# Edge pass of a graph attention layer: two vector operands in PSUM, the turned one-hot on ScalarE, boundary rows spread over the steps

## The edit

- `IOTA_PS`: a copy of the row 0..127, and `WEIGHT_PS`: the weights of quarter 0, both in PSUM bank 4. The one-hots (L1498) read the first instead of `iota_w` in SBUF, and DVE's `scale` (L1507) the second instead of the ring's last columns. ACT writes `WEIGHT_PS` with one more Exp in `weigh`.
- `make_turned` moves from DVE to ACT, as relu(1 - |node - dst|) in two activations, behind the scales of quarter 2 and ahead of `weigh`.
- Only the tiles that hold edges are gathered: 499 instead of 504. For the others the score columns of the ring are set to -1e30 by a memset in the last step.
- Two mask buffers, so a step's masks are loaded one step earlier.
- The boundary work is spread: PE transposes two steps after the block's end, multiplies with `W_in` after three and with `W_agg` after four; ACT follows (`between`, ahead of `weigh`), SP stores after three and five; DVE's part stays whole.
- DVE's order: one-hots of quarter 1 go behind `scale`; in `begin`, one-hots of quarter 0 go ahead of `shift`.

```diff
+        IOTA_PS = PS[:, 4, 0:P]
+        WEIGHT_PS = PS[:, 4, 2 * P:2 * P + QT * H].rearrange("p (t h) -> p t h", h=H)
...
+        def real_of(s, q):
+            return max(0, min(QT, TILES - s * U - q * QT))
+        def ended(s, steps):
+            return CHUNK_END.index(s - steps) if s - steps in CHUNK_END else None
...
                 for s in range(SUBS):
                     step(s // G, s % G, last=(s == SUBS - 1))
-                    if s - 1 in CHUNK_END:
-                        part(CHUNK_END.index(s - 1))
-                part(NC - 1)
-                part(NC)
+                    behind(s)
+                finish()
...
-                            for u in range(q * QT, (q + 1) * QT):
+                            for u in range(q * QT, q * QT + real_of(s, q)):
...
+                def make_turned(i, j):
+                    act.wait_ge(s_db, num(i, j, 16, 16))
+                    act.wait_ge(s_er, num(i, j, 1, 1))
+                    act.activation(onehotT, dst_b, ACT.Abs, scale=-1.0, bias=nodeid[:, bass.ds(num(i, j, 1, 0), 1)]
+                                   ).then_inc(s_ab, 1)
+                    act.wait_ge(s_ab, num(i, j, 1, 1))
+                    act.activation(onehotT, onehotT, ACT.Relu, scale=-1.0, bias=1.0).then_inc(s_oT, 1)
...
                     act.wait_ge(s_bk, num(i, j, 1, 1))
+                    act.activation(WEIGHT_PS, by_head(BACK_PS)[:, :, 0:QT].rearrange("p h t -> p t h"), ACT.Exp)
                     act.activation(tiles, by_head(BACK_PS).rearrange("p h t -> p t h"), ACT.Exp).then_inc(s_ex, 1)
...
                     for half in range(2):
                         scale(i, j, 2, half)
+                    if inside(*far):
+                        make_turned(*far)
+                    if isinstance(i, int):
+                        between(i * G + j)
...
+                def between(s):
+                    if ended(s, 3) is not None:
+                        turned(ended(s, 3))
+                    if ended(s, 4) is not None:
+                        input_kept(ended(s, 4))
+                    if ended(s, 5) is not None:
+                        rows_kept(ended(s, 5))
...
+                def behind(s):
+                    if ended(s, 2) is not None:
+                        turn_rows(ended(s, 2))
+                    if ended(s, 3) is not None:
+                        input_rows(ended(s, 3))
+                    if ended(s, 4) is not None:
+                        next_rows(ended(s, 4))
+                def finish():
+                    part(NC - 1)
+                    part(NC)
...
-                        onehot[:, q * QT:(q + 1) * QT, :], iota_w[:, :].unsqueeze(1).to_broadcast([P, QT, P]),
+                        onehot[:, q * QT:(q + 1) * QT, :], IOTA_PS.unsqueeze(1).to_broadcast([P, QT, P]),
...
-                    dve.tensor_tensor(rows, rows, ring[:, tiles, F:FE].unsqueeze(3).to_broadcast([P, QT, H, D]), ALU.mult
+                    dve.tensor_tensor(rows, rows, WEIGHT_PS.unsqueeze(3).to_broadcast([P, QT, H, D]), ALU.mult
...
-                    if inside(*far):
-                        make_turned(*far)
                     if not last:
                         carry(*nxt)
                         onehots(*nxt, 0)
                         shift(*nxt, now=(i, j))
-                        onehots(*nxt, 1)
...
                     if not last:
                         scale(*nxt)
+                        onehots(*nxt, 1)
...
-                def load_masks(i, j):
-                    wait_past(sp, s_c4, num(i, j, 1, 0))
+                def load_masks(i, j, v, behind):
+                    wait_past(sp, s_c4, num(i, j, 1, 1 - behind))
```

More of the change, by code:

```diff
@@ L1080, in inside, with mask_slot, masks_past @@
             return not isinstance(i, int) or i * G + j < SUBS
+        def real_of(s, q):
+            return max(0, min(QT, TILES - s * U - q * QT))
+        s_mk = [sem(f"masks_loaded{v}") for v in range(2)]
+        def mask_slot(i, j):
+            return (i * G + j) % 2 if isinstance(i, int) else 0
+        def masks_past(i, j):
+            return (i * G + j) // 2 * 80 + 80 if isinstance(i, int) else num(i, j, 80, 80)
         X1_STEPS = 5
@@ L1201, in step @@
                 def step(i, j, last=False):
-                    nxt = after(i, j, 1)
+                    nxt, far = after(i, j, 1), ahead(i, j)
                     for half in range(2):
                         scale(i, j, 2, half)
-                    if not isinstance(i, int):
+                    if inside(*far):
+                        make_turned(*far)
+                    if isinstance(i, int):
+                        between(i * G + j)
+                    else:
                         for q in range(NQT):
@@ L1243, in part @@
                     if not first:
-                        rest(c - 1)
+                        input_kept(c - 1)
+                        rows_kept(c - 1)
+                def between(s):
[6 more added lines that the diff above has]
+                def behind(s):
+                    if ended(s, 1) is not None:
+                        root(ended(s, 1))
+                def finish():
+                    turned(NC - 2)
+                    input_kept(NC - 2)
+                    root(NC - 1)
+                    rows_kept(NC - 2)
+                    turned(NC - 1)
+                    input_kept(NC - 1)
+                    rows_kept(NC - 1)
                 def begin(dynamic):
@@ L1249, in begin @@
                             act.copy(idx_ring[:, q * QT:(q + 1) * QT], fidx_i[:, q * QT:(q + 1) * QT]).then_inc(s_ix, 1)
+                    for v in range(2 if dynamic else 3):
+                        make_turned(0, v)
                     weigh(0, 0)
@@ L1253, in begin @@
                         scale(0, 0, 1, half)
-                walk(act, step, part, begin)
+                walk(act, step, part, begin, behind, finish)
             @block.tensor
@@ L1364, in part, with input_rows @@
                     mm.then_inc(s_t2, 1)
+                def input_rows(d):
                     pe.wait_ge(s_ht, d + 1)
@@ L1391, in _ @@
                 pe.wait_ge(built.evicted, NREAL)
-                walk(pe, step, part, begin)
+                walk(pe, step, part, begin, behind, finish)
             @block.vector
@@ L1506, in scale @@
                     rows = ring[:, tiles, 0:F].rearrange("p u (h d) -> p u h d", h=H)
[L1507 removed]
+                    dve.tensor_tensor(rows, rows, WEIGHT_PS.unsqueeze(3).to_broadcast([P, QT, H, D]), ALU.mult
                                       ).then_inc(s_sd, 1)
                 def step(i, j, last=False):
[L1511 removed]
+                    nxt, then = after(i, j, 1), after(i, j, 2)
                     if not isinstance(i, int):
@@ L1565, in begin, with behind, finish @@
                     carry(0, 0, first=True)
+                    onehots(0, 0, 0)
                     shift(0, 0)
-                    onehots(0, 0, 0)
+                    scale(0, 0)
                     onehots(0, 0, 1)
-                    scale(0, 0)
-                walk(dve, step, part, begin)
+                def behind(s):
+                    if ended(s, 1) is not None:
+                        part(ended(s, 1))
+                def finish():
+                    part(NC - 1)
+                walk(dve, step, part, begin, behind, finish)
             @block.sync
@@ L1686, in _ @@
                         if s + 2 < SUBS:
-                            load_masks(*at(s + 2))
+                            load_masks(*at(s + 2), s % 2, 2)
                         store_group(i, j)
[L1689 to L1692, removed]
-                    load_h(NC - 1, 16 * (SUBS + G))
[L1694 to L1698, removed]
+                        if ended(s, 3) is not None:
+                            store_x1(ended(s, 3))
+                        if ended(s, 4) is not None:
+                            reload(ended(s, 4))
+                        if ended(s, 5) is not None:
+                            store_y(ended(s, 5))
+                    load_h(NC - 1, 16 * (SUBS + G))
+                    for c in range(NC - 2, NC):
+                        store_x1(c)
+                        store_y(c)
                     finished()
@@ L1717, in _ @@
                     finished()
-                    for s, per in ((s_mk, 16 * (H + 1)), (s_db, 16), (s_ew, 16)):
+                    for s, per in ((s_mk[0], 16 * (H + 1)), (s_db, 16), (s_ew, 16)):
                         sp.wait_ge(s, n * (G * per) + 2 * per)
```

91 lines of the change are left out of this document (54 added, 37 removed).

## The program it belongs to

```
feat_all = einsum('ni,rhid->rnhd', h, conv_weights)        # h = relu(layernorm(x))
el = sum(feat_all[type, src] * attn_l[type]);  er = sum(feat_all[type, dst] * attn_r[type])
e  = leaky_relu(el + er, 0.2)                              # one score per edge and head
ex = exp(e - segment_max(e, dst)[dst]);  alpha = ex / segment_sum(ex, dst)[dst]
x  = x + segment_sum(alpha * feat_all[type, src], dst) + h_bias
h  = relu(layernorm(x)) @ W_in + b_in
3 times: h = relu(segment_mean(h[src], dst) @ W_agg[l] + h @ W_self[l] + b_hid[l])
out = x + h @ W_out + b_out
```

## Baseline

| | |
|---|---|
| median of 3 runs | 2130.17 us (2130.0 to 2139.79) |
| profiled execution | 2133.06 us, its span 2131.2 us |
| POOL busy | 581.9 us (27%), 549 instructions |
| PE busy | 1807.6 us (85%) |
| DVE busy | 1121.5 us (53%) |
| ACT busy | 1018.7 us (48%) |
| first and last gather of the edge pass start | 536.81 and 1228.70 us |
| last phase's first load | 1313.92 us |

### One profiled run, no edit

How to read it: one execution, slowest core, us unless ns; L and a number is a source line. 1 busy time by engine, 2 the same in 40 slices (tenths; PEclk the granted TensorE clock), 3 DMA queues, 4 the chain that set the end, 5 groups by cost and what they waited for, 6 DMA issues and landing times. The chain is left out here.

```text
span 2131.2 us, 26122 instructions
## 1 busy us (share of the span) xinstructions
PE 1807.6 (85%) x7604; PEld 1253.3 (59%) x7605; DVE 1121.5 (53%) x3166; ACT 1018.7 (48%) x2372; POOL 581.9 (27%) x549
## 2 busy tenths in 40 slices
PE   1269999999577888888878854899989999999998
PEld 1054344444455666565655633677778777877777
DVE  4858788888465867677766652545452000311011
ACT  0035455555254556555564643444446454554442
POOL 2500000000777777777777700000000000000000
PEclk9669999999677778888787997999999999999999
DMA  4215555555655556565655523433324333363432
GB/s 125 80 14 169 164 191 184 196 195 202 177 135 142 153 146 173 141 173 140 175 163 140 146 70 128 130 104 119 104 66 137 111 111 118 92 210 122 137 122 61
DMA packets 285459, 291.32 MB, mean 137 GB/s; under 512 B 88753, under 2 KB 248182, under 8 KB 285046
## 3 DMA queue, kind: packets, MB, share of 16 engines
q1 hardware_dynamic: 235094, 186.23, 28.6%
q0 software_dynamic: 24192, 67.12, 12.4%
q10 hardware_dynamic: 26016, 36.15, 4.7%
HBM read 201.92 MB, written 87.48 MB: 136 GB/s over the span
## 5 line engine op out<-in xcount | busy, mean ns | idle before, releaser
L1125 POOL DMA_INDIRECT work<-feat_tab,fidx_i x504 | 538.4, 1068 | 589.8 <-issue 586.8
L2027 PE MATMUL PS<-a_pe,y_hi 128*128 128x512 f32 (+2 forms) x1440 | 555.7, 392 | 32.9 <-ACT a_pe L1924 32.9
L2027 PE MATMUL PS<-a_pe,y_lo 128*128 128x512 f32 (+2 forms) x1440 | 536.3, 379 | 0.0
L1924 ACT ACTIVATE a_pe<-a_in 128x1536 fp32r<-128x1536 f16 (+1 forms) x240 | 329.5, 1377 | 341.7 <-PE PS L2027 328.1
L2027 PEld LDWEIGHTS PS<-a_pe,y_hi 128*128 128x128 f32 (+1 forms) x1440 | 273.1, 190 | 102.5 <-ACT a_pe L1924 34.5
L1185 ACT ACTIVATE work<-work 128x64 f32<-128x64 f32 x1344 | 325.2, 332 | 0.0
L1330 PE MATMUL PS<-work,stg 128*128 128x260 f32 x1008 | 314.9, 467 | 3.9 <-ACT work L1185 2.3
L2027 PEld LDWEIGHTS PS<-a_pe,y_lo 128*128 128x128 f32 (+1 forms) x1440 | 273.6, 190 | 54.9 <-issue 6.7
L1330 PEld LDWEIGHTS PS<-work,stg 128*128 128x128 f32 x1008 | 223.1, 233 | 66.2 <-issue 23.8
L255 DVE TENSOR_SCALAR side<-iota_c,work 128x512 f16<-128x512 f16 x705 | 245.4, 348 | 0.0
L1270 PE MATMUL PS<-wbuf,hT 128*128 128x512 f32 x480 | 228.1, 598 | 0.0
(11 more groups left out here) (253 smaller groups left out, 1697.0 us busy)
## 6 DMA issues: line engine op xcount, KB each, us to landing
a_in<-a_tab SPq DMA_DIRECT2D x210, 384.0 KB, 3.3
feat_tab<-stg ACTq DMA_DIRECT2D x120, 260.0 KB, 2.1
a_tab<-side SPq DMA_DIRECT2D x235, 128.0 KB, 1.8
stg<-dst_tab SPq DMA_DIRECT2D x42, 384.0 KB, 3.9
work<-feat_tab,fidx_i POOLq DMA_INDIRECT x504, 3.1
h_tab<-outs SPq DMA_DIRECT2D x42, 130.0 KB, 2.2
h_tab<-outs SPq DMA_DIRECT2D x8, 520.0 KB, 4.1
stg<-h_tab SPq DMA_DIRECT2D x8, 520.0 KB, 4.1
```

What stands on the lines that cost most here:

```text
L1125: pool.indirect_dma_start(out=ring[:, s, 0:FE], out_offset=None, in_=feat_tab[:, :], in_offset=bass.IndirectOffsetOnAxis(ap=idx, axis=0)). ...
L1924: act.activation(a_pe[:, load % A_PE, :, 0:n], a_in[:, load % A_IN, :, 0:n], ACT.Copy).then_inc(s_conv, 1)
L2027: mm = pe.matmul(SUMS(ug, n)[:, f, :], y[0:rows_of, kb, f * P:(f + 1) * P], a_pe[0:rows_of, load % A_PE, kb % KB, 0:n], start=(kb == 0 and ...
```

## On the chip

The edit saved 2.8% of the run time.

The changed kernel takes 2074.47 us (2072.4 to 2078.08, 4 runs) against 2132.66 (2130.0 to 2139.79, 4 runs): ratio 0.9724, 95% interval 0.9694 to 0.9753, faster. On another chip the same kernel gave 2070.05 and 0.9698 (0.9673 to 0.9723). The forecast was 2060, in a range of 2050 to 2082. The profiled execution took 2072.4 us, its span is 2070.6, 60.6 less than before; 71.2 were forecast. One run of all that follow, 3625.33 us among those with the W_agg product of block 34 later, stands far from its five fellows (2063.14 to 2073.31) and is in no ratio.

The account below looks back on a forecast made before the run. POOL, issuing gathers back to back, bounds the edge pass. POOL saves 62.5 us, start +1, score(41) +0.7, tail -10.4: in all -71.2, giving 2060 us; own range 2052 to 2070, with ring waits 2050 to 2082 (8 in 10).

Parts of the forecast that it names:

- Bound and stretch: Edge pass: POOL issues gathers back to back; 61.6 us of stretch beside DVE instructions, of which 8 us should stay.
- PSUM costs nothing as a source: DVE's one-hots and scale: reading one operand from PSUM leaves their durations unchanged; bounds 0 and 2.6 us a step.
- Turned one-hot on ACT: Edge-pass step: two ACT instructions, 3.1 to 3.2 us, nearly fit ACT's 3.01 us wait; POOL loses 17.9 us of stretch.
- Pads: End of edge pass: 5 gathers fewer save 6.2 us; 0.7 is given back as the last score's lag becomes 4.9.
- the part on boundary rows: Boundary blocks: spreading their work counts 0 inside the pass, bounds -3 and +20; worth something only at the end.
- Tail: After the last score: two PE rounds instead of three, 56.5 us against 66.9, 10.4 saved, bounds 6 and 13.
- Ring waits: Rival, edge pass: lag behind a block's 10 us on DVE makes faster POOL await quarter sums; +20, 2080; chance 6%.

## Review

### Why the prediction was right, and where it was not

*Bound and stretch.* Right: POOL issued back to back, and 36.4 + 17.9 us of stretch belonged to DVE instructions. 5.5 us stayed (8 forecast), beside L1625 (2.8) and L1633 (2.0), the boundary instructions named. The operands' share is shown from both sides (28.7 us lost without them, 37.7 won with them alone).

*PSUM costs nothing as a source.* Right, 0.684 and 1.222 us.

*Turned one-hot on ACT.* 1.559 and 1.483 us, 3.04 us (3.1 to 3.2 forecast), with no added table load per step. It fills ACT's hole: the longer one-hot made late steps 1.5 us longer. That it also puts SP's loads of `dst` and the masks behind ACT was not in the prediction; the waits for masks were 0.7 us here, and 14.3 and 20.5 us in the run with the longer one-hot and the run with the boundary rows in one piece.

*Pads.* This is the step that failed: "score(41) comes 11.5 us behind score(40), which follows its gathers by 2.1, so 4.9 us behind the last gather's end". I took a bare late step behind a step that had caught up. But the steps behind the block of step 34 carry PE's spread products, which stand in PE's order ahead of the turned scores. Score(40) was already 7.1 and 5.7 us late in the two traces, and the last step took 17.3 us with the long W_agg product and 14.0 with the short one. Less the 8.7 us of the last 7 gathers that is the lag of 15.7 and 10.9 us; the pads' 6.2 us bought nothing, and of the 11 us that were missing in the profiled execution this makes 10.8 (6.0 by the other trace). With both products moved away the lag was still 8.5 and 6.7 us, so they are not all of the error. DVE's 10 us block had left the score of step 37 11.5 us behind its gathers in the first trace, and the steps worked off only 3 us each (8.5, then 5.5 us); without the products score(40) still followed by 3.8 and 3.1 us. What makes the last step 13.5 and 12.4 us there instead of 11.5 stays open. In the part on boundary rows I had counted spreading as 0 inside the pass, since "that lag is absorbed by the ring"; true for POOL (3 to 5 us of waits in the two traces), not at the end, where nothing absorbs it.

*Tail.* 60.1 and 59.7 us in the changed kernel's two traces, 56.5 forecast; 6.8 saved instead of 10.4. In the first trace the first round starts 1.4 us later, and takes 15.8 instead of 14.0 us: its transposes and its W_in product ran at the lower clock (1.97 us at a granted 0.50 and 5.32, instead of 1.07 and 3.7). The last round takes 17.05 instead of 16.7.

*Ring waits*, the rival of 6%, took 3 to 5 us, not 20; it came true where the boundary rows stayed in one piece (16.4 and 20.1 us).

*Luck.* The forecast's own range was 2052 to 2070; 2074.47 lies outside it, and the other chip's 2070.05 at its edge. The wide range holds both because it had been stretched to 2082 for the ring waits, which did not come; what came instead, the lag, had no term. In the profiled execution POOL, the lag and the tail missed by 15.9 us together, and a pass that began 3.8 us early hid a quarter of that.

The Trainium skill ("SBUF — State Buffer", "Who interferes with whom") has it that a DVE instruction with two SBUF inputs contends with a GpSimd instruction that reads SBUF. The runs here bear this out for the indirect gather, which reads its indices from SBUF. It infers beside it that descriptor generation needs the pair's write interface, so that such an instruction would leave it alone; here the gather is held up (1.97 us at 926.99 against 0.95 with the PSUM operand).

### What to carry to other kernels

When an engine that only issues is the bound, sort its long instructions by what ends a fixed time before them. Where that is an instruction with two SBUF operands, moving one of them to PSUM can be enough. Work that is hidden in the steady state can come back at the end of a pass, when the last steps no longer wait for the bound: look there at what each engine has queued ahead of the chain. Do not keep a saving (the pads, the second mask buffer) on the books when the stage's last wait is another.

### What the runs showed that I had not expected

The boundary products, 8 or 16 matmuls behind a full step, differ in length in different steps of one execution, and in the same step of two executions of one kernel (W_agg behind step 38: 3.70 and 6.33 us). In the changed kernel's two traces W_agg took 3.70 or 6.3 us inside the pass, W_in 3.68, 5.38 or 6.2 to 6.5; other runs have values between (5.39 for W_agg, 4.9 to 5.3 for W_in). The short ones have a granted clock of 1.00 throughout. The 5.38 ones begin at 1.00 and have a mean of 0.68, so the clock fell inside them; before the longest it had already fallen (0.50 in the us before, mean 0.57 to 0.59 in them), and it reads 1.00 again behind them all. What decides where it falls stays open. The two orders of DVE's instructions around the scale cost the same once the two constants lie in different banks (one-hots of quarter 1 ahead of scale: 2071.14 against 2070.05 us for the change as it is).
